# Attention outputs sent through device memory for normalising, maxima turned on VectorE, and K split in pairs: a gated cross-attention block

## The chip, the cores and the metric

The kernel runs on one core of a Trainium2 chip. The metric is the device time of one execution in microseconds; the kernel before took 659.16 us (median of three runs, 658.68 to 660.21).

## The reference

For 8 batch elements of 256 queries and 1601 context rows, all with 128 channels in float32, with 16 heads of 8 channels:

```python
q, k, v = split_heads(layernorm(x) @ Wq + bq), split_heads(ctx @ Wk + bk), split_heads(ctx @ Wv + bv)
attn = softmax(q @ k.T / sqrt(8) + mask)           # per head, over 1601 keys
x = x + tanh(g_xattn) * (merge_heads(attn @ v) @ Wo + bo)
h = gelu(lora_linear(layernorm(x), W_fc, b_fc, A_fc, B_fc))          # 128 -> 512
x = x + tanh(g_ffn) * lora_linear(h, W_proj, b_proj, A_proj, B_proj) # 512 -> 128
```

`lora_linear` uses the weights rounded to 8 bits and adds twice a product of rank 16. The attention output of a head is a sum of exponentials times values, divided by the sum of the exponentials; the maximum over the keys is subtracted ahead of the exponential.

## The kernel before

All five engines run their own programs and meet at semaphores. The work has three parts.

The first 94 us project context and queries to K, V and Q for all batch elements. K is cut into three bf16 parts (so that bf16 products keep the precision); the parts for later batch elements are made on GpSimd (`split_k`, L601: four operations on 128x1601 per element, one in each unit) and stored in memory by SP.

The main part is 32 units, u = 4 i + g: batch element i and group g of four heads. A unit has 13 steps, one for each tile of 128 keys (`unit`, L1461 on TensorE). In step t TensorE does in this order:

- `sweep2(t + 2)`, L1325: four bf16 matmuls (line 1346, "S2" below) that write the scores of key tile t+2, keys on partitions, into two of three PSUM banks (the ring, banks 4 to 6). Rows of the operands hold the negated maximum, so that PSUM has score minus maximum. It waits in `ring_free` for the exponentials that free its banks.
- chunks of scores of later units with queries on partitions, into PSUM banks 0 to 3 (`chunk`, L1281, matmuls in line 1298): 16 per unit and only for their maximum. A chunk waits until VectorE is through with the chunk two before. Three of the 13 steps have two chunks. In unit u, chunks 13 to 15 of unit u+1 and 0 to 12 of unit u+2 are done.
- the turns: a transpose by matmul of the next unit's maxima in step 3 (`turn_max`, L1320), of the last unit's output in step 4 (`turn_o`, L1369), and in group 0 the turn back of a batch element's normalised outputs in step 8 (`turn_back`, L1376) and the output projection in step 11 (`project_o`, L1383).
- `multiply_v(t)`, L1355: exponentials times values (line 1364), which sums over the 13 steps in bank 7. Each head takes 32 output partitions: 8 channels and, from a column of ones in `v_op`, the sum of the exponentials.

ScalarE takes the exponentials (line 898, two of 128x512 per step) and copies out of PSUM: the unit's output (`take_o`, L869, which step 0 of the next unit waits for), the turned output (L879), the turned maxima (L864), and per element L883 and L888. VectorE takes the maxima of the chunks (line 1041) and, when the 16 are done, their joint negated maximum (line 1048). GpSimd splits the turned maxima into three bf16 parts (`split_max`, L636), normalises the turned outputs (`normalise`, L659, with 1/x as a power of -1 on 128x8), spreads V, and does the second layernorm in group 1. SP stores the split maxima to memory and loads them back into row 0 to 2 of the query operands (`load_max`, L514; lines 520, 523), and brings each unit's K and Q operands (`load_unit`, L478: ten DMAs), V, and in group 0 the store and load of K (L421, L433).

The order on each engine is written out in the code; `ORDER` (L93) fixes which PSUM bank of the ring a step or turn gets. The last part (`feed_forward`, L1527) widens, applies the Gelu, narrows and stores each batch element. The outputs of the last batch element are normalised at its head.

## Time and profile before

| | |
|---|---|
| median of 3 runs | 659.16 us |
| profiled execution, its own time | 661.62 us |
| its span, first to last instruction | 659.3 us |
| mean granted TensorE clock | 0.984 of full |
| matmul busy | 622.4 us |
| VectorE busy | 549.2 us |
| ScalarE busy | 547.4 us |
| GpSimd busy | 278.1 us |
| DMA moved | 77.52 MB, mean 118 GB/s |

Busy time is time with an instruction under way; matmuls are pipelined, so that a busy TensorE need not be at its peak. Between about 114 and 565 us every batch element repeats the one before it to a few hundredths of a microsecond.

### The profile page before, as it was taken

The numbers are of one execution on the slowest core, as the hardware profiler recorded it, in microseconds if no ns is written. First come the engines' busy times: TensorE is split into PE (matmuls) and PEld (weight loads), VectorE is DVE, ScalarE is ACT, GpSimd is POOL, SyncE is SP. The second block draws the span as 40 slices with busy tenths as digits, with TensorE's granted clock in tenths as the row PEclk, the third lists the DMA queues.
The fourth block names the chain that finished last, engine by engine and source line by source line (L and its number), as shares of the span: only waits on it lengthen the run. The fifth ranks groups of instructions, "written<-read, shape, count | busy, mean of one in ns | idle before, by whom it ended". The sixth has DMA issues, their size and how long they took to land.

```text
span 659.3 us, 17025 instructions
## 1 busy us (share of the span) xinstructions
PE 622.4 (94%) x6822; PEld 268.3 (41%) x6822; DVE 549.2 (83%) x652; ACT 547.4 (83%) x1092; POOL 278.1 (42%) x490
## 2 busy tenths in 40 slices
PE   6979989999999999999999999999999999999998
PEld 4746543333333333333333333333333333333487
DVE  7966768999999999999999999999999999964041
ACT  5746658999999999999999999999999999996553
POOL 3045325564275428443834383438342722260100
PEclk9989989999999999999999999999999999998899
DMA  8999982454624262426342624262425242000001
GB/s 302 312 333 354 319 324 53 104 143 94 174 57 108 59 173 57 106 58 172 61 108 55 166 55 114 53 176 51 104 52 127 52 102 51 3 3 1 1 25 42
DMA packets 47354, 77.52 MB, mean 118 GB/s; under 512 B 9871, under 2 KB 32439, under 8 KB 47274
## 3 DMA queue, kind: packets, MB, share of 16 engines
q1 hardware_dynamic: 45140, 71.27, 40.7%
q10 hardware_dynamic: 2134, 5.14, 2.5%
q8 instruction: 56, 0.92, 0.6%
q14 instruction: 24, 0.20, 0.1%
HBM read 49.54 MB, written 26.53 MB: 115 GB/s over the span
## 4 chain that ended last, share of the span: by engine, by line
PE 58%; DVE 18%; ACT 8%; SPq 7%; issue 5%; DMA 4%; POOLq 0%; DVEq 0%; POOL 0%; ACTq 0%
PE ps L1364 24%; DVE mx_part L1041 16%; PE ps L1346 13%; PE ps L1298 12%; ACT pt L898 7%; PE ps L1404 2%; PE ps L1417 2%; SPq L438 2%; DMA k_scr<-mask_q 1%; PE ps L1323 1%; SPq L458 1%; DMA q_ops<-q_scr 1%; DMA q_scr<-q_first 1%; DVE mx_neg L1048 1%; PE ps L1386 1%
## 5 line engine op out<-in xcount | busy, mean ns | idle before, releaser
L1041 DVE TENSOR_REDUCE mx_part<-ps 128x2 f32<-128x800 f32 (+1 forms) x512 | 482.3, 988 | 44.8 <-PE ps L1298 34.4
L898 ACT ACTIVATE pt<-ps 128x512 f32<-128x512 f32 (+1 forms) x832 | 451.9, 596 | 54.1 <-PE ps L1346 40.8
L1364 PE MATMUL ps<-pt,v_op 128*32 128x256 f32 (+1 forms) x3328 | 269.7, 396 | 7.8 <-issue 7.8
L1298 PE MATMUL ps<-k_op,q_ops 54*128 54x400 bf16 (+1 forms) x1024 | 174.3, 337 | 0.4 <-DMA q_ops<-q_scr 0.4
L1346 PE MATMUL ps<-q_ops,k_op 54*128 54x256 bf16 (+1 forms) x1664 | 164.5, 276 | 6.1 <-ACT pt L898 1.8
L1364 PEld LDWEIGHTS ps<-pt,v_op 128*32 128x32 f32 (+1 forms) x3328 | 66.8, 108 | 102.3 <-ACT pt L898 52.4
L1346 PEld LDWEIGHTS ps<-q_ops,k_op 54*128 54x128 bf16 (+1 forms) x1664 | 57.1, 96 | 103.5 <-ACT pt L898 82.2
L1298 PEld LDWEIGHTS ps<-k_op,q_ops 54*128 54x128 bf16 x1024 | 49.5, 93 | 121.2 <-issue 59.7
L641 POOL CAST mx_bf<-mx_t 8x128 bf16<-8x128 f32 x32 | 9.0, 282 | 185.4 <-ACT mx_t L864 174.2
L663 POOL TENSOR_TENSOR o_inv<-work,one_neg 128x8 f32<-128x8 f32 x32 | 52.8, 1649 | 21.3 <-ACT work L879 18.7
L610 POOL CAST k_pool<-k_pool 128x1601 bf16<-128x1601 f32 x7 | 10.7, 1523 | 55.0 <-DMA k_pool<-k_scr 47.5
L1212 PE MATMUL ps<-w_qkv,work 128*128 128x128 f32 (+1 forms) x208 | 31.3, 291 | 0.1
L1212 PEld LDWEIGHTS ps<-w_qkv,work 128*128 128x128 f32 (+1 forms) x208 | 27.4, 197 | 9.7 <-issue 6.6
L1204 PE MATMUL ps<-work,w_qkv 128*128 128x512 f32 (+1 forms) x64 | 29.8, 549 | 1.4 <-ACT mask_q L794 0.6
L1195 PE MATMUL ps<-ident,work 128*128 128x128 f32 (+1 forms) x104 | 18.3, 291 | 9.1 <-DMA work<-in_ctx 4.1
L772 ACT ACTIVATE work<-ps 128x512 f32<-128x512 f32 (+1 forms) x32 | 16.2, 506 | 12.5 <-issue 5.7
L928 ACT ACTIVATE pt<-ps,b_fc 128x256 f32<-128x256 f32 x32 | 13.1, 476 | 13.3 <-PE ps L1404 13.1
L803 ACT ACTIVATE v_op<-ps 128x512 f32<-128x512 f32 (+1 forms) x32 | 16.5, 517 | 9.0 <-PE ps L1212 8.9
L616 POOL TENSOR_TENSOR k_pool<-k_pool 128x1601 bf16<-128x1601 f32 x7 | 22.8, 3250 | 0.1
L682 POOL TENSOR_TENSOR work<-work 128x64 f32<-128x64 f32 (+4 forms) x80 | 19.3, 241 | 6.3
L612 POOL TENSOR_TENSOR k_pool<-k_pool 128x1601 f32<-128x1601 f32 x7 | 21.1, 3017 | 0.1
L1195 PEld LDWEIGHTS ps<-ident,work 128*128 128x128 f32 (+1 forms) x104 | 12.3, 148 | 13.2 <-issue 6.6
(165 smaller groups left out, 442.9 us busy)
## 6 DMA issues: line engine op xcount, KB each, us to landing
k_scr<-k_pool SPq DMA_DIRECT2D x24, 400.2 KB, 5.5
k_op<-k_scr SPq DMA_DIRECT2D x64, 150.1 KB
k_op<-k_scr SPq DMA_DIRECT2D x64, 100.1 KB
v_scr<-v_op SPq DMA_DIRECT2D x8, 768.0 KB
q_ops<-q_scr SPq DMA_DIRECT2D x128, 48.0 KB
v_in<-v_scr SPq DMA_DIRECT2D x8, 768.0 KB
k_pool<-k_scr SPq DMA_DIRECT2D x7, 800.5 KB, 7.6
work<-in_ctx ACTq DMA_DIRECT2D x6, 768.0 KB
```

Source lines behind the costliest of these rows:

```text
L612: ins = nc.gpsimd.tensor_tensor(k32r, k32r, k_parts[:, 0, :], ALU.subtract)
L616: ins = nc.gpsimd.tensor_tensor(k_parts[:, 2, :], k32r, k_parts[:, 1, :], ALU.subtract)
L663: link(nc.gpsimd.tensor_tensor(o_inv[:, :, :], turned[:, :, :, HD], one_neg[:, :, :], ALU.pow))
L682: link(nc.gpsimd.tensor_tensor(part[:, :, 0:w], part[:, :, 0:w], part[:, :, w:2 * w], ALU.add))
L898: act.activation(pt[0:r, slot, hb * BANK:(hb + 1) * BANK], bank(step_bank(g, t, hb))[0:r, :], ACT.Exp).then_inc(exp_done, 1)
L1041: nc.vector.tensor_reduce(mx_part[:, g % 2, :, pr, qt, n], ps[:, 2 * (c % 2):2 * (c % 2) + 2, 0:hi - lo], AX.X, ALU.max).then_inc(s1_done, 1)
L1195: m = nc.tensor.transpose(bank(ctx_bank(n))[:, (t % 4) * P:(t % 4) * P + r], ctx_in[0:r, p, t, :], ident[0:r, 0:r])
L1204: nc.tensor.matmul(bank(5)[:, 0:hi - lo], w_qkv[:, 1, :], ctxT[:, p, lo:hi], start=True, stop=True).then_inc(k_ps, 1)
L1212: m = nc.tensor.matmul(bank(6)[0:r, (t % 4) * D:(t % 4 + 1) * D], ctxT[:, p, t * P:t * P + r], w_qkv[:, 2, :], start=True, stop=True)
L1298: m = nc.tensor.matmul(outs[hb], q1_op[half(hb, 0, KR), slot, pr, qt * P:(qt + 1) * P], kv_k[half(hb, 0, KR), slot, pr, lo:hi], start=(arm ...
L1346: m = nc.tensor.matmul(outs[hb][:, pr, :], kv_k[half(hb, 0, KR), slot, pr, t * P:t * P + r], q2_op[half(hb, 0, KR), slot, pr, :], start=(a ...
L1364: m = nc.tensor.matmul(bank(PV_BANK)[32 * h:32 * h + 32, 0:S], v_op[0:r, g, t, h, :], pt[0:r, (KT * g + t) % 4, (h % 2) * BANK + (h // 2) ...
```

## The change

The turns on TensorE go away.

Outputs: each unit's raw output (`o_raw`, heads on partitions, sums of exponentials as rows) is stored by SP to a new tensor in memory, `o_scr` (`store_o`, one DMA). The ones in `v_op` now fill eight columns, so that the sum of the exponentials stands in eight rows. When the four units of a batch element are stored, SP loads them back with eight DMAs (`load_o`, one for each of the 8 channels), which bring the numerators of all heads into one 128x256 tile and the denominators into another. VectorE inverts the denominators in one operation (`invert`, group 2, step 3, of the next batch element), GpSimd multiplies (`normalise`), and the projection uses `Wo` with its rows in the order of channel and head (`w_o2`, eight more loads). It is in group 2, step 9, and adding it to x and the second layernorm move to group 3.

Maxima: the joint maximum of unit u is taken behind the first chunk of unit u+1 in VectorE's order, and turned behind its second by VectorE's own transpose of 32x32 blocks, so that the turned maxima lie in four blocks of 32 partitions. GpSimd's splits run on 128x32 and not 8x128, and the store to memory is four DMAs and not one. TensorE's turn, ScalarE's copy and the bank in the ring go.

K: `split_k` runs two of its operations behind group 1 and two behind group 2, and none behind groups 0 and 3.

Tail: the store, loads, inversion, product and projection of the last batch element are placed between the feed-forward rounds of batch elements 1 to 3, and the loops are written out.

```diff
-    MX_STEP, O_STEP, OT_STEP, Y_STEP = 3, 4, 8, 11
+    INV_STEP, Y_STEP = 3, 9
@@ ORDER: the maxima's, outputs' and turned-back banks go
-            if t_ == MX_STEP:
-                ORDER.append(("m", g_))
-            if t_ == O_STEP:
-                ORDER.append(("o", g_))
-            if g_ == 0 and t_ == OT_STEP:
-                ORDER.append(("b",))
-            if g_ == 0 and t_ == Y_STEP:
+            if g_ == 2 and t_ == Y_STEP:
                 ORDER.append(("y",))
@@ SP
-                sp.dma_start(mx_scr[par], mx_bf[:, par, :, :]).then_inc(mx_stored, 16)
-                sp.wait_ge(mx_stored, 16 * (u + 1))
+                for a in range(P // 32):
+                    sp.dma_start(mx_scr[par, :, :, 32 * a:32 * a + 32], mx_bf[32 * a:32 * a + HG * QT, par, :, :]).then_inc(mx_stored, 16)
+                sp.wait_ge(mx_stored, 64 * (u + 1))
...
+            def store_o(u):
+                sp.wait_ge(o_done, u + 1 + 4)
+                if u % G == 0 and u >= 2 * G:
+                    sp.wait_ge(od_loaded, 16 * HD * (u // G - 1))
+                sp.dma_start(o_scr[u // G % 2, u % G], o_raw[:, u % 2, :]).then_inc(o_stored[u % 2], 16)
+
+            def load_o(n_):
+                for p in range(2):
+                    sp.wait_ge(o_stored[p], 16 * G // 2 * n_)
+                sp.wait_ge(oT_ready, n_)
+                heads = o_scr[(n_ - 1) % 2].rearrange("g (h n r) s -> (g h) n r s", h=HG, n=4)
+                for d in range(HD):
+                    sp.dma_start(od[NH * d:NH * (d + 1), :, :], heads[:, 0:2, d, :]).then_inc(od_loaded, 16)
...
-                    sp.wait_ge(o_done, G * i + g + 1)
+                    store_o(u - 1)
                     if g == 0:
                         sp.wait_ge(k_stored, 48 * (i + 1))
                     load_unit(i, g)
+                elif u:
+                    store_o(u - 1)
                 if u + 1 < G * B:
                     load_max(u + 1)
+                if u > G and u % G == 1:
+                    load_o(u // G)
...
+                if u == 1:
+                    load_wo()
@@ GpSimd
+            def normalise(n_):
+                pool.wait_ge(o_inv_ready, n_)
+                pool.wait_ge(y_ps, n_)
+                nc.gpsimd.tensor_tensor(oT, o_num, o_den, ALU.mult).then_inc(oT_ready, 1)
...
-                if g == 1:
+                if g == 3:
                     add_y(i)
...
-                normalise(u, (g - 1) % G)
...
+                if g == 2 and i:
+                    normalise(i)
-                if g == 1:
+                if g == 3:
                     center(i)
...
-                if i + 2 < B:
-                    split_k(i + 2, g)
+                if i + 2 < B and g in (1, 2):
+                    split_k(i + 2, 2 * g - 2)
+                    split_k(i + 2, 2 * g - 1)
@@ ScalarE
             def take_o(u, par):
                 act.wait_ge(pv_done, KT * (u + 1) + 4)
+                if u > 1:
+                    act.wait_ge(o_stored[par], 16 * (u // 2))
                 act.activation(o_raw[:, par, :], bank(PV_BANK)[:, 0:S], ACT.Copy).then_inc(o_done, 1)
...
-                    if t == O_STEP + LOOK:
-                        take_turned(i, g, ring_bank(("o", g)))
-                    if g == 0 and t == OT_STEP + LOOK:
-                        take_oT(i, ring_bank(("b",)))
-                    if g == 1 and t == Y_STEP + LOOK - KT:
+                    if g == 2 and t == Y_STEP + LOOK:
                         take_y(i, ring_bank(("y",)))
-                    if t == MX_STEP + LOOK and not (last and g == G - 1):
-                        take_max(G * i + g + 1, ring_bank(("m", g)))
@@ VectorE
+            def turn_max(u):
+                dve.wait_ge(mx_ready, u + 1)
+                if u > 1:
+                    dve.wait_ge(mx_split, 4 * (u - 1))
+                nc.vector.transpose(mx_t[:, u % 2, :], mx_neg[:, u % 2, :]).then_inc(mx_ev, 1)
+
+            def reduce_max(u):
+                if u > 1:
+                    dve.wait_ge(mx_ev, u - 1)
+                dve.wait_ge(s1_done, CHUNKS * (u + 1))
+                nc.vector.tensor_reduce(mx_neg[:, u % 2, 0:HG * QT], mx_part[...], AX.X, ALU.max, negate=True).then_inc(mx_ready, 1)
...
+                if c == 0 and u:
+                    reduce_max(u - 1)
+                if c == 1 and u:
+                    turn_max(u - 1)
+                if u == G * B - 1 and c == CHUNKS - 1:
+                    reduce_max(u)
+                    turn_max(u)
+
+            def invert(n_):
+                dve.wait_ge(od_loaded, 16 * HD * n_)
+                nc.vector.reciprocal(o_den, o_den).then_inc(o_inv_ready, 1)
...
+                    if g == 2 and t == INV_STEP and i:
+                        invert(i)
@@ VectorE, tail
-            normalise(B * G, G - 1, PV_BANK)
-            take_oT(B, PV_BANK)
-            take_x(2)
-            take_y(B, PV_BANK)
-            norm_last()
-            finish(0)
-            scale_last()
+            for b in range(B - 3):
+                take_x(b + 2)
+                finish(b)
+                if b == 1:
+                    invert(B)
+                    normalise_last()
+                if b == 2:
+                    take_y(B, PV_BANK)
+                    norm_last()
+                if b == 3:
+                    scale_last()
@@ TensorE, in a unit
-                    if t == MX_STEP and not final:
-                        ring_free(("m", g), i)
-                        turn_max(G * i + g + 1, (g + 1) % 2, ring_bank(("m", g)))
-                    if t == O_STEP:
-                        ring_free(("o", g), i)
-                        turn_o(G * i + g, (g - 1) % 2, ring_bank(("o", g)))
-                    if g == 0 and t == OT_STEP:
-                        ring_free(("b",), i)
-                        turn_back(i, ring_bank(("b",)))
-                    if g == 0 and t == Y_STEP:
+                    if g == 2 and t == Y_STEP:
@@ TensorE, tail
-                turn_o(B * G, 1, PV_BANK)
                 widen(1)
-                turn_back(B, PV_BANK)
-                turn_x(2)
-                narrow(0)
-                project_o(B, PV_BANK)
-                widen(2)
-                for b in range(1, B - 3):
+                for b in range(0, B - 3):
                     turn_x(b + 2)
                     narrow(b)
+                    if b == 2:
+                        project_o(B, PV_BANK)
                     widen(b + 2)
```

## Rows read from the trace of the kernel before

**Rows 1.** Busy time by stretch: stretch, length, PE, PEld, DVE, ACT, POOL, clock, DMA, GB/s.
```profile
178.00:242.50 64.50, 62.24 (x772) 22.77 (x772) 60.47 (x69) 59.39 (x119) 32.88 (x58) 1.00 0.43 98
```
**Rows 2.** Instructions in order of time, PE, one unit: start, us, engine, line, operation.
```profile
264.26 0.39 PE L1346 MATMUL ps<-q_ops,k_op 54*128 54x256 bf16 x4
264.89 0.27 PE L1323 MATMUL ps<-ident,mx_neg 128*8 128x128 f32 x1 [0.23 <-DVE mx_neg L1048]
...
265.66 0.34 PE L1298 MATMUL ps<-k_op,q_ops 54*128 54x400 bf16 x2
265.84 0.39 PE L1346 MATMUL ps<-q_ops,k_op 54*128 54x256 bf16 x4
...
266.33 0.44 PE L1373 MATMUL ps<-ident,work 128*128 128x128 f32 x2
...
267.41 0.39 PE L1346 MATMUL ps<-q_ops,k_op 54*128 54x256 bf16 x4
...
268.50 0.39 PE L1346 MATMUL ps<-q_ops,k_op 54*128 54x256 bf16 x4
...
271.06 0.34 PE L1298 MATMUL ps<-k_op,q_ops 54*128 54x400 bf16 x2
...
274.25 0.38 PE L1346 MATMUL ps<-q_ops,k_op 54*128 54x256 bf16 x4
```
**Rows 3.** The same view, ACT, the same unit.
```profile
265.67 0.25 ACT L864 ACTIVATE mx_t<-ps 8x128 f32<-8x128 f32 x1
...
267.85 6.67 ACT L898 ACTIVATE pt<-ps 128x512 f32<-128x512 f32 x12 [0.21 <-PE ps L1346]
```
**Rows 4.** The same view, PE, a turn back in group 0.
```profile
302.51 0.39 PE L1346 MATMUL ps<-q_ops,k_op 54*128 54x256 bf16 x4
...
303.01 0.44 PE L1380 MATMUL ps<-ident,work 128*128 128x128 f32 x2
...
304.08 0.39 PE L1346 MATMUL ps<-q_ops,k_op 54*128 54x256 bf16 x4
```
**Rows 5.** The chain that ended last: start, us, what.
```profile
180.41 3.70 DVE mx_part L1041 x4
```
**Rows 6.** Instructions in order of time, PE, tail.
```profile
625.99 0.44 PE L1373 MATMUL ps<-ident,work 128*128 128x128 f32 x2 [0.51 <-ACT work L869]
...
635.80 1.99 PE L1404 MATMUL ps<-v_op,w_fcT 128*128 128x256 f32 x8 [1.25 <-DVE v_op L1091]
```
**Rows 7.** The same view, DVE, the joint maximum and the next chunk.
```profile
280.40 0.19 DVE L1048 TENSOR_REDUCE mx_neg<-mx_part 128x8 f32<-128x32 f32 x1
280.50 0.98 DVE L1041 TENSOR_REDUCE mx_part<-ps 128x2 f32<-128x802 f32 x1
```
**Rows 8.** Single lines of VectorE: duration ns min/median/max, first and last start.
```profile
L1131 DVE RECIPROCAL inv_s<-inv_s x1: 165/165/165, 598.5 to 598.5; 128x2 f32<-128x2 f32 x1
L1056 DVE RECIPROCAL o_inv<-ps x1: 208/208/208, 626.5 to 626.5; 128x8 f32<-128x8 f32 x1
L1057 DVE TENSOR_TENSOR work<-ps,o_inv x1: 225/225/225, 626.8 to 626.8; 128x64 f32<-128x64 f32 x1
```
**Rows 9.** Instructions in order of time, DVE, a copy in the tail.
```profile
628.41 0.42 DVE L1063 COPY work<-ps 128x256 f32<-128x256 f32 x1 [1.41 <-PE ps L1380]
```
**Rows 10.** The same view, SP's DMA queue, two units and a K store.
```profile
267.98 0.28 SPq L520 DMA_DIRECT2D mx_scr<-mx_bf  x1
269.28 0.56 SPq L523 DMA_DIRECT2D q_ops<-mx_scr  x2
...
301.34 2.23 SPq L421 DMA_DIRECT2D k_scr<-k_pool  x3
...
316.34 0.28 SPq L520 DMA_DIRECT2D mx_scr<-mx_bf  x1
318.09 0.56 SPq L523 DMA_DIRECT2D q_ops<-mx_scr  x2
```
**Rows 11.** The page's DMA issues: out<-in, count, KB each, us to landing.
```profile
k_pool<-k_scr SPq DMA_DIRECT2D x7, 800.5 KB, 7.6
```

More of the change, by code:

```diff
@@ L219, in flamingo_block @@
         w0 = 0
-        oT = work[:, w0:w0 + S]
+        od = sb("od", [P, 2, S], fp32)
+        o_num, o_den = od[:, 0, :], od[:, 1, :]
+        w_o2 = work[:, w0:w0 + D]
         w0 = w0 + S
@@ L234, in flamingo_block @@
         o_raw = work[:, o_rest:o_rest + 2 * S].rearrange("p (b s) -> p b s", b=2)
-        o_q = work[:, o_rest + 2 * S:o_rest + 2 * S + QT * D].rearrange("p (t d) -> p t d", t=QT)
+        oT = work[:, o_rest + 2 * S:o_rest + 3 * S]
         blT_pj = sb("blT_pj", [RANK, D], fp32)
-        o_inv = sb("o_inv", [P, QT, HG], fp32)
         inv_s = sb("inv_s", [P, 4], fp32)
@@ L333, in flamingo_block @@
         o_done = sem("o_done")
-        o_turned = sem("o_turned")
-        o_norm = sem("o_norm")
-        oT_ps = sem("oT_ps")
+        o_stored = [sem(f"o_stored{p}") for p in range(2)]
+        od_loaded = sem("od_loaded")
+        wo2_loaded = sem("wo2_loaded")
+        o_inv_ready = sem("o_inv_ready")
         oT_ready = sem("oT_ready")
@@ L534, in load_ffn, with load_wo @@
                 sp.dma_start(a_pj, io["L0_ffn_A_proj"]).then_inc(weights_loaded, 16)
+            def store_o(u):
[10 more added lines that the diff above has]
+                    sp.dma_start(od[NH * d:NH * (d + 1), :, :], heads[:, 0:2, d, :]).then_inc(od_loaded, 16)
+            def load_wo():
+                for d in range(HD):
+                    sp.dma_start(w_o2[NH * d:NH * (d + 1), :],
+                                 io["L0_xattn_Wo"].rearrange("(h d) n -> d h n", d=HD)[d]).then_inc(wo2_loaded, 16)
             for u in range(G * B):
@@ L585, in _ @@
             nc.gpsimd.memset(half_neg[:, :], -0.5)
-            nc.gpsimd.memset(one_neg[:, :, :], -1.0)
             link(nc.gpsimd.memset(ones_m[:, :], 0.0))
@@ L592, in _ @@
             nc.gpsimd.memset(x_all[:, 0:QT, :], 0.0).then_inc(work_set, 1)
-            nc.gpsimd.memset(work[:, o_rest:o_rest + 2 * S + QT * D], 1.0).then_inc(work_set, 1)
+            nc.gpsimd.memset(oT, 1.0).then_inc(oT_ready, 1)
             def rstd_x(part):
@@ L627, in clear_v @@
                 link(nc.gpsimd.memset(v_op[:, lo:hi, :, :, :], 0.0))
-                link(nc.gpsimd.memset(v_op[:, lo:hi, :, :, HD:HD + 1], 1.0))
+                link(nc.gpsimd.memset(v_op[:, lo:hi, :, :, HD:2 * HD], 1.0))
             def spread_v(b, g):
@@ L845, in _ @@
                         take_q(b - 3, 7)
-                if n == MX_AT:
-                    act.wait_ge(mxT_ps, 1)
-                    act.activation(mx_t[:, 0, :], bank(7)[0:HG * QT, 0:P], ACT.Copy).then_inc(mx_ev, 1)
                 if n == MX_AT + 1:
                     act.wait_ge(mx_split, 4)
-                    act.dma_start(mx_scr[0], mx_bf[:, 0, :, :]).then_inc(mx_stored, 16)
+                    for a in range(P // 32):
+                        act.dma_start(mx_scr[0, :, :, 32 * a:32 * a + 32], mx_bf[32 * a:32 * a + HG * QT, 0, :, :]).then_inc(mx_stored, 16)
                 if n == MX_AT + 3:
-                    act.wait_ge(mx_stored, 16)
+                    act.wait_ge(mx_stored, 64)
                     for hb in range(2):
@@ L939, in link @@
                 dve.wait_ge(dve_chain, n[0])
-            for s_, d_ in ((pv_done, 4), (o_done, 4), (out_stored[0], 16), (out_stored[1], 16), (o_norm, 1), (out_ready, 1)):
+            for s_, d_ in ((pv_done, 4), (o_done, 4), (out_stored[0], 16), (out_stored[1], 16), (out_ready, 1)):
                 dve.sem_inc(s_, d_)
@@ L1304, in ring_free @@
                 n = PLACE[what] - RING
-                if isinstance(i, int) and i == B - 1 and ORDER[n] == ("m", G - 1) and n > 0:
-                    n -= RING
                 was, j = ORDER[n], (i if n >= 0 else i - 1)
@@ L1367, in multiply_v @@
                 m.then_inc(pv_done, 1)
-            def turn_o(u, par, bank_):
-                pe.wait_ge(o_done, u + 4)
-                for t in range(QT):
-                    m = nc.tensor.transpose(bank(bank_)[:, t * P:(t + 1) * P], o_raw[:, par, t * P:(t + 1) * P], ident[:, :])
-                m.then_inc(o_turned, 1)
-            def turn_back(n_, bank_):
-                pe.wait_ge(o_norm, G * n_ + 1 + 1)
-                for t in range(QT):
-                    m = nc.tensor.transpose(bank(bank_)[:, t * P:(t + 1) * P], o_q[:, t, :], ident[:, :])
-                m.then_inc(oT_ps, 1)
             def project_o(n_, bank_):
                 pe.wait_ge(oT_ready, n_ + 1)
+                pe.wait_ge(wo2_loaded, 16 * HD)
                 for t in range(QT):
-                    m = nc.tensor.matmul(bank(bank_)[:, t * D:(t + 1) * D], oT[:, t * P:(t + 1) * P], w_o[:, :],
+                    m = nc.tensor.matmul(bank(bank_)[:, t * D:(t + 1) * D], oT[:, t * P:(t + 1) * P], w_o2,
                                          start=True, stop=True)
```

91 lines of the change are left out of this document (20 added, 71 removed).

## The prediction

> **What bounds the kernel now.** First the busy times by stretch [rows 1]. Six stretches of 64.50 us, from 113.5 on, one for each batch element, are alike to 0.1 us (one is shown). In each the matmuls are busy for 62.2 of 64.5 us at full clock, VectorE for 60.5. Such busy times do not say who leads, so the second view is the order of the matmuls in one unit of work (one of the 32 pairs of batch element and group of four heads; 13 key tiles, "steps") [rows 2]. A step begins with four S2 matmuls (L1346), and I read the time from one such start to the next. The reader is to see three kinds.
>
> Plain steps take 1.09 us (267.41 to 268.50). This is a loop of latencies: the exponential starts 0.44 us after S2 (267.41 to 267.85) [rows 3], takes 0.60, and 0.06 later the next S2 starts, since three PSUM banks are shared by two-bank steps. Both halves of a pair are 1.09 us of ScalarE's row, so it has no room to make up for delays.
>
> Steps with a turn take about 0.49 more: 264.26 to 265.84, with the turn of the maxima (L1323, which also stood 0.23 for VectorE), is 1.58; 265.84 to 267.41, with the turn of the outputs (L1373), is 1.57 [rows 2]. In group 0 there is a third, the turn back (L1380): 302.51 to 304.08 is again 1.57 [rows 4].
>
> VectorE is the other half. Four chunk maxima in a row last 3.70 us [rows 5], one 0.98: a pitch of (3.70-0.98)/3 = 0.90 us. The 16 of a unit fill 14.5 of its 15.85 us, so once TensorE is quicker VectorE is late next. TensorE may write chunk c only when VectorE has finished chunk c-2.
>
> **Part by part: what is removed.**
> - Maxima turn on TensorE: 31 steps in the units go from 1.58 to 1.08 or 1.09. 31 x 0.50 = 15.5 us.
> - Turn of the outputs: 32 steps, 1.57 to 1.09. 32 x 0.48 = 15.4.
> - Turn back: 8 x 0.48 = 3.8.
> - The copies on ScalarE (three per unit) and the normalising on GpSimd go too; neither is at the end of a wait once the turns are gone, so nothing more for them.
> - Tail: the last outputs' normalising leaves the head of the feed-forward part. TensorE waits there 0.51 us for the copied output and 1.25 for VectorE [rows 6]. The second wait goes whole; of the first, most comes back, because the first down projection then stands for the Gelus. I take 1.6 us (bounds 0.5 and 2.3). The last store, eight loads, division and projection lie beside the feed-forward rounds of other batch elements and are needed only by the last.
>
> Sum removed: 15.5+15.4+3.8+1.6 = 36.3 us. What keeps its cost: the output projection (once per batch element, moved to group 2), and the stand at each unit's first value multiply.
>
> **What is added on VectorE.** (a) The final maximum is now issued behind the next unit's first chunk: it no longer stands for the chunk before it. Today the next chunk starts 0.10 us after it [rows 7]; so 0.10. (b) A 128x32 transpose, behind the second chunk. No such row. The bounds are 0.10 (the small reduction just named) and 0.40 (the two-source 128x64 operation takes 0.225 [rows 8], doubled for a slow path). I take 0.15, as it is nearest to the small operations' row.
>
> Do they reach TensorE? Chunk 1 of the unit is written at 265.66, chunk 7 at 271.06: 5.40 us later, and between them lies one turn step; without its turn, 4.92. VectorE needs, from chunk 1 being written to chunk 5 being finished, 0.39 (265.66 to the start of its maximum) + the transpose + 4 x 0.90 + 0.98 + 0.06 for the signal = 5.03 + 0.15. So TensorE will stand at chunk 7 for 5.18-4.92 = 0.26 us, in each of the 30 units that still write it: 7.8 us. The transpose comes through in full, the rest of VectorE's time does not.
>
> (c) The reciprocal. Before, GpSimd inverted 8 numbers per row for every unit; now VectorE inverts a 128x256 tile once per batch element, at step 3 of group 2, right ahead of that critical run of chunks. The rows: a reciprocal of 2 per row takes 165 ns, one of 8 takes 208 [rows 8]. 43 ns for 6 elements is 7.2 ns each, whereas an operation at one element per cycle with 64 per row takes 225 ns in all. So 165 + 254 x 7.2 = 1990 ns; behind a queue that is full, its pitch is about 1.9 us. Bounds: 0.42 us (one element per cycle, as VectorE's 128x256 copies in the tail [rows 9]) and 2.3. I take 1.9. Nothing hides it: it delays chunk 2 and all behind it, up to the stand at chunk 7. It counts where chunks follow, batch elements 1 to 6: 6 x 1.9 = 11.4 us. At element 7 VectorE has no chunks left.
> The Trainium skill, page "VectorE: DVE Perf Modes", section "Walkthrough: the 8-slice pipeline in each mode", says that Reciprocal divides iteratively with a repeat count of 8. By eight cycles an element, an estimate from that page is 2.1 us plus the fixed part, and six of them would make 13 rather than 11.4.
>
> **What is added on the queues.** The maxima of the next unit must be back in the operands by the S2 of step 11. Today: S2 of step 3 at 264.26, the copy of the turned maxima starts at 265.67 and ends at 265.92 [rows 3], store issued 267.98, loads 269.28 [rows 10], needed at 274.25: 10.0 us after step 3's S2. After the change the transposed tile is ready about 2.37 after that S2 (chunk 1 at 0.88, its maximum 0.39 later, 0.90, 0.2) and not 1.66: 0.7 later. The store is four DMAs and not one: three more issues at 0.28, 0.84 later. GpSimd's four splits I leave as they are. Loads then are issued at 5.0+0.7+0.8 = 6.6 to 7.1, and land, at a store's round trip of 1.30 (quiet) to 1.75 us (busy queue) [rows 10], at 8.1 to 8.9. The need is at 10.0-0.98+0.26 = 9.3. So 0.4 to 1.2 us of margin: hidden, but thinly.
>
> In group 1 it is not hidden, I think. The K store and load of 2 MB, which SP issues behind the maxima in group 0 (from 301.34) [rows 10], land over the next 9 to 10 us (K load 7.6 us to landing [rows 11]) and then the unit's own operands follow, 6 us of packets. They start 1.6 later in a unit that is 1.6 shorter and had 1.1 more (turn back and projection) before; so they reach some 3 us further into group 1, where the maxima queue behind them. I take 0.8 us late, bounds 0 and 2.5, for 6 elements: 4.8 us. The output's store and eight loads per batch element go behind the maxima and have more than a unit before the reciprocal asks for them; at nothing. K splitting by twos on GpSimd in groups 1 and 2 has idle GpSimd time to lie in: nothing. The start: three more DMA issues on ScalarE lie in its waits there (0 to 1 us lost, a matmul gained): nothing.
> The Trainium skill, page "DMA: Bandwidth & Descriptors", section "Anatomy of one DMA — SWDGE (gpsimd) path", puts a fixed 2 us on a DMA, mostly the write receipt. By two such round trips an estimate is 0.7 + 0.7 us more than mine, which just uses up the margin; the trace's own 1.30 to 1.75 decides here.
>
> **Sum.** Added 7.8+11.4+4.8 = 24.0, removed 36.3: 12.3 us less. The profiled span is 659.3 us (661.6 with what lies around it) and the median of the runs 659.2, so the median goes to about 647.
>
> **Rivals.**
> 1. The reciprocal runs at one element per cycle. For it: it is a plain one-input operation. Against: the slope of the two rows. It would then cost 6 x 0.4 = 2.4 instead of 11.4: 638.
> 2. Slower than before: the maxima come back late in every unit. Place: S2 of step 11; price: each us by which they miss 9.3 counts 30 times; it decides from 9.3 + 12.3/30 = 9.7, that is 1.2 us after my 8.5. For it: four stores in 64-byte pieces and two memory round trips in series, and a thin margin. Against: loads in 256-byte pieces are issued as quickly as one piece today. At 1.6 us later than 8.5 (10.1): 647 + 30 x 0.8 = 671.
> 3. The transpose is dear, 0.4 us: 30 x 0.25 more: 655.
> 4. The jam in group 1 does not form: 642.
>
> **Chances.** Forecast 0.55; rival 1 0.10; rival 2 0.12 (with three parts in four of it slower than 659); rival 3 0.10; rival 4 0.13. The likeliest's own range is 642 to 652. The range for 8 in 10 reaches to rival 1 and past rival 3: 636 to 660. A measurement here tells 0.2% (1.3 us) from no change. Faster 0.88, same 0.02, slower 0.10.
>
> **What the profile after would show.** S2 to S2 of steps 3 and 4 at 1.08 and 1.09, no row for a turn in the units; a RECIPROCAL of 128x256 at about 2.0 us, seven or eight of them; TensorE standing before chunk 7 about 0.26 us, and 2 us in group 2; a batch element at 4 x (15.85-0.98+0.26) + 0.65 (projection) + 1.9 + 0.8 = 63.9, or 63.0 where no K is loaded, against 64.5; no 1.25 us wait behind L1091 in the tail. Wrong would make it: a wait of S2 on the maxima's load in every unit, a reciprocal under 1 us, or a transpose over 0.4 us; and a clock that falls in another place, which the rows of before cannot foretell.

## The result and the profile after

The changed kernel takes 675.88 us (median of 4 runs, 669.66 to 677.25) against 658.92 us for the kernel before on the same chip (656.61 to 660.21): a ratio of 1.024, 95% interval 1.017 to 1.031. The prediction said 647.0 us, 636 to 660, and faster. It was wrong, in size and in sign. Its step that failed is the wait for the maxima in group 1: 0.8 us an element forecast, 2.3 to 3.0 measured, with a fall of the clock behind it that had no price. The profiled execution took 677.25 us (span 675.4) and is the longest of the four. Medians, here and below, are of all executions of a kernel; the ratios are of the means of those within 1.5% of its fastest.

What the change was to bring is there. TensorE after, in order of time, in unit 9 (to be laid beside [rows 2]):

```profile
253.99 0.39 PE L1346 MATMUL ps<-q_ops,k_op 54*128 54x256 bf16 x4
...
255.08 0.39 PE L1346 MATMUL ps<-q_ops,k_op 54*128 54x256 bf16 x4
...
256.17 0.39 PE L1346 MATMUL ps<-q_ops,k_op 54*128 54x256 bf16 x4
...
259.57 0.39 PE L1346 MATMUL ps<-q_ops,k_op 54*128 54x256 bf16 x4
...
260.85 0.39 PE L1346 MATMUL ps<-q_ops,k_op 54*128 54x256 bf16 x4
...
261.94 0.41 PE L1346 MATMUL ps<-q_ops,k_op 54*65 54x256 bf16 x4
...
266.16 0.39 PE L1346 MATMUL ps<-q_ops,k_op 54*128 54x256 bf16 x4 [2.81 <-DMA q_ops<-mx_scr]
...
269.17 0.63 PE L1346 MATMUL ps<-q_ops,k_op 54*128 54x256 bf16 x4
269.60 0.54 PE L1311 MATMUL ps<-k_op,q_ops 54*128 54x400 bf16 x2
270.07 1.08 PE L1364 MATMUL ps<-pt,v_op 128*32 128x256 f32 x8
271.08 0.61 PE L1346 MATMUL ps<-q_ops,k_op 54*128 54x256 bf16 x4
```

The first three lines are the starts of steps 3, 4 and 5: both steps last 1.09 us, where they took 1.58 and 1.57. Lines four and five are step 8 at 1.28 us, 0.2 over its 1.08 before. A unit with nothing else in it now lasts 15.07 us (235.22 to 250.29 from S2 to S2), against 15.85 before.

What follows is new. The S2 of step 11 should come 1.26 us behind 261.94 and comes at 266.16: TensorE stands for the load of the maxima. And behind the stand the same instructions are slower: four S2 matmuls 0.63 instead of 0.39, eight value multiplies 1.08 instead of 0.64. The busy times by stretch say what that is (stretch, length, then busy us of PE, PEld, DVE, ACT, POOL, granted clock, DMA share, GB/s; beside [rows 1]):

```profile
182.00:246.00 64.00, 59.60 (x714) 20.52 (x714) 58.18 (x70) 54.49 (x104) 23.94 (x51) 0.95 0.45 106
197.50:204.30 6.80, 6.34 (x56) 1.94 (x56) 3.26 (x4) 4.30 (x9) 0.00 (x0) 0.60 0.39 101
265.00:274.00 9.00, 7.84 (x66) 2.33 (x70) 4.36 (x5) 4.73 (x10) 0.00 (x0) 0.62 0.42 97
```

The granted clock, 1.00 in [rows 1], falls to about 0.6 in the stretches behind the stands: each holds 6.8 us at 0.5 (1.2 of 2.4 GHz). In units 0 to 30 of the kernel before, the clock was down once, near 100 us. Now it falls behind six of the stands: the five in group 1 and one in unit 1.

Who is late with the maxima? SP's queue, from unit 8 into unit 9 (start, us, line, transfer; beside [rows 10]):

```profile
242.59 2.77 SPq L515 DMA_DIRECT2D mx_scr<-mx_bf  x4
246.43 0.56 SPq L518 DMA_DIRECT2D q_ops<-mx_scr  x2
247.03 2.26 SPq L415 DMA_DIRECT2D k_scr<-k_pool  x3
249.39 1.07 SPq L427 DMA_DIRECT2D k_pool<-k_scr  x1
251.03 0.45 SPq L536 DMA_DIRECT2D o_scr<-work  x1
254.41 1.07 SPq L475 DMA_DIRECT2D k_op<-k_scr  x3
...
259.52 2.87 SPq L515 DMA_DIRECT2D mx_scr<-mx_bf  x4
263.94 0.87 SPq L518 DMA_DIRECT2D q_ops<-mx_scr  x2
```

The K store is issued at 247.03, behind unit 8's maxima. Then the queue is silent from 251.5 to 254.41, because the loads of a new batch element's operands wait until that K store has landed. They take until 259.4; only then come the stores of the maxima, and the loads at 263.94. The waits of both engines, and last SP's same wait in the kernel before (engine, line, waited for: us in total, times, longest):

```profile
PEld ps L1346 <- DMA q_ops<-mx_scr: 19.0, 16, 3.1
PE ps L1346 <- DMA q_ops<-mx_scr: 15.3, 10, 2.8
...
SPq L475 <- DMA k_scr<-k_pool: 16.4, 6, 3.2
...
SPq L544 <- DMA k_scr<-k_pool: 24.9, 6, 4.9
```

So SP stood for the K store in the kernel before as well, and longer; there the maxima still came in time. Nor does a K store alone make TensorE stand. Unit 24 stores K too, but has no K load behind it, as none is left to bring. SP's queue from there into unit 25:

```profile
520.19 2.26 SPq L415 DMA_DIRECT2D k_scr<-k_pool  x3
...
526.32 1.05 SPq L475 DMA_DIRECT2D k_op<-k_scr  x3
...
531.00 2.86 SPq L515 DMA_DIRECT2D mx_scr<-mx_bf  x4
```

The operands' loads begin 6.1 us behind the start of the K store and not 7.4, the maxima's stores are issued 7.4 us into the unit and not 9.2, and step 10 of unit 25 lasts 1.33 us. As far as this one unit shows, it takes the K store and the K load together to make the stand.

The four stores take 2.77 to 2.87 us to issue. The one DMA they replace took 0.28.

VectorE's new operations, by line (busy us, mean ns):

```profile
L1068 DVE RECIPROCAL od<-od 128x256 f32<-128x256 f32 x8 | 13.7, 1714 | 0.0
L1039 DVE STREAM_TRANSPOSE mx_t<-mx_neg 128x32 f32<-128x32 f32 x32 | 6.4, 202 | 0.0
```

Step by step the whole difference of the two spans (16.1 us) is found. I read all 13 steps of units 0 to 29 from S2 to S2. The plain pattern with its new costs is 466.1 us, where the same units took 486.4 before (2.1 of it slow steps in unit 0). On top come 17.6 us of stands in step 10 (2.26, 2.97, 2.38, 2.60 and 2.35 in units 5, 9, 13, 17 and 21, 1.58 and 1.45 in units 2 and 12, 2.0 in small ones), 2.9 in step 2 of unit 1, and 18.1 of slow steps, of which 2.4 are unit 0's and 15.7 lie behind the six stands. That gives 504.7 (+18.3). The last two units and the tail are 2.5 shorter (73.75 us against 76.23), the opening 0.3 longer.

In the opening something else is new. ScalarE, its instructions and its DMA issues:

```profile
81.43 0.73 ACTq L872 DMA_DIRECT2D mx_scr<-mx_bf  x1
...
82.21 4.29 ACTq L872 DMA_DIRECT2D mx_scr<-mx_bf  x3
86.54 0.60 ACT L794 ACTIVATE work<-ps 128x512 f32<-128x512 f32 x1 [4.49 <-issue]
```

ScalarE's program issues the four stores of the first unit's maxima, and its activations stand 4.49 us behind them; TensorE stood 2.29 us for ScalarE at 87.19.

### The profile page after: what moved, and what is told of

It is laid out like the page before. It is cut to its first block, busy times and chain, and to the rows that moved or that the text cites. A ratio compares the mean times of both kernels' runs of the same rounds, so it can differ in the third digit from the quotient of the medians.

```text
span 675.4 us, 16784 instructions
## 1 busy us (share of the span) xinstructions
PE 621.7 (92%) x6706; PEld 257.5 (38%) x6706; DVE 558.0 (83%) x691; ACT 532.7 (79%) x1020; POOL 209.6 (31%) x432
## 4 chain that ended last, share of the span: by engine, by line
PE 48%; DMA 14%; SPq 13%; DVE 11%; issue 8%; ACT 3%; POOL 1%; ACTq 1%; POOLq 0%; DVEq 0%
PE ps L1364 18%; PE ps L1311 9%; PE ps L1346 9%; DVE mx_part L1053 8%; SPq L515 5%; DMA mx_scr<-mx_bf 5%; DMA k_scr<-k_pool 5%; SPq L475 2%; PE ps L1225 2%; PE ps L1404 2%; PE ps L1217 2%; DMA q_ops<-mx_scr 2%; PE ps L1391 2%; ACT pt L901 1%; DVE od L1068 1%
## 5 line engine op out<-in xcount | busy, mean ns | idle before, releaser
L1364 PE MATMUL ps<-pt,v_op 128*32 128x256 f32 (+1 forms) x3328 | 278.8, 408 | 6.6 <-issue 6.6
L1311 PE MATMUL ps<-k_op,q_ops 54*128 54x400 bf16 (+1 forms) x1024 | 179.5, 347 | 15.0 <-DVE mx_part L1053 8.0
L1346 PE MATMUL ps<-q_ops,k_op 54*128 54x256 bf16 (+1 forms) x1664 | 169.8, 284 | 18.2 <-DMA q_ops<-mx_scr 15.3
L666 POOL CAST mx_bf<-mx_t 128x32 bf16<-128x32 f32 x32 | 6.7, 209 | 333.2 <-DVE mx_t L1039 319.5
L1404 PE MATMUL ps<-w_pjT,pt 128*128 128x128 f32 x128 | 16.0, 278 | 0.1
L658 POOL COPY v_op<-v_in 128x384 f32<-128x384 f32 x32 | 16.1, 502 | 0.1
```

The lines of the kernel that those rows point to most:

```text
L1311: m = nc.tensor.matmul(outs[hb], q1_op[half(hb, 0, KR), slot, pr, qt * P:(qt + 1) * P], kv_k[half(hb, 0, KR), slot, pr, lo:hi], start=(arm ...
L1346: m = nc.tensor.matmul(outs[hb][:, pr, :], kv_k[half(hb, 0, KR), slot, pr, t * P:t * P + r], q2_op[half(hb, 0, KR), slot, pr, :], start=(a ...
L1364: m = nc.tensor.matmul(bank(PV_BANK)[32 * h:32 * h + 32, 0:S], v_op[0:r, g, t, h, :], pt[0:r, (KT * g + t) % 4, (h % 2) * BANK + (h // 2) ...
L1404: m = nc.tensor.matmul(bank(4 + p)[:, t * D:(t + 1) * D], hT[:, p, c, t * P:(t + 1) * P], w_pjT[:, c, :], start=(c == 0), stop=(c == FC - 1))
```

## Experiments

My theory after the first look: the steps of the sum are about right, and the loss is one thing that it had at 0.8 us an element and that costs 2.3 to 3 us plus a clock that falls behind it. Rival A: the new round trip of the maxima is too long in itself, whatever is queued. Rival B: VectorE's added work sets the pace. Rival C: the clock falls for another reason than the stand. The nine kernels are called e1 to e9 in the order in which they stand here. e3 and e4 are the changed kernel with one edit each; the others add one edit after another to it.

**The K store a unit earlier.**

```diff
-                if u % G == 0 and 0 < u // G < B - 1:
-                    store_k(u // G + 1)
-                    if u // G + 2 < B:
-                        load_k(u // G + 2)
+                if u % G == G - 1 and u // G + 2 < B:
+                    store_k(u // G + 2)
+                if u % G == 0 and 0 < u // G and u // G + 2 < B:
+                    load_k(u // G + 2)
```

> The kernel after, with the K store issued one unit earlier (behind the maxima of group 3, not of group 0); the K load stays in group 0. Theory A (the K store's landing holds SP, so that the unit's operand loads and behind them the maxima of group 1 come 2.3 to 3.0 us late, and the clock halves behind that stand): the five stands of 2.3 to 3.0 us in step 11 of group 1 and the five half-clock stretches behind them go, 5 x 2.5 + 5 x 2.5 = 25 us, so 650 to 653 us. Theory B (the four-part store of the maxima and its round trip alone are too long, in every unit): the stands stay, over 668. Theory C (the clock halves because TensorE has less to do since the turns went, not because of the stand): the stands go but the half-clock stretches stay, 661 to 665.

Measured: 665.07 us (10 runs, 658.95 to 673.45), ratio to before 1.0035 (0.9993 to 1.0078). In units 5, 9, 13, 17 and 21 step 10 is at 1.26 to 1.85 us, and the clock does not fall behind any of them. The time is still over the expected 650 to 653. A new stand of 4.5 us appears in unit 4 (step 10 lasts 5.78), the one in unit 2 grows to 2.0, and the clock falls behind both. The first unit also begins at 101.21 us and not at 96.99. SP's queue there:

```profile
168.41 0.56 SPq L518 DMA_DIRECT2D q_ops<-mx_scr  x2
169.01 0.33 SPq L522 DMA_DIRECT2D a_fc<-in_L_ffn_A_fc  x1
...
171.41 1.44 SPq L528 DMA_DIRECT2D work<-in_L_ffn_W_proj  x1
...
173.37 2.37 SPq L415 DMA_DIRECT2D k_scr<-k_pool  x3
175.79 1.20 SPq L536 DMA_DIRECT2D o_scr<-work  x1
177.04 2.29 SPq L475 DMA_DIRECT2D k_op<-k_scr  x3
```

The feed-forward weights and the moved K store now meet in one unit, and the next unit's operands, which took 1.07 us to issue, take 2.29. So the stands in group 1 need the K store in its old place: this is shown. That it takes the K load behind it as well is seen in unit 25 alone.

**Unit 3's operands ahead of the maxima as well.**

```diff
+                if u == 0:
+                    sp.wait_ge(k32_stored[1], 32)
+                    first_rows(3)
+                    load_unit(0, 3)
                 if u + 1 < G * B:
                     load_max(u + 1)
...
-                if u == 0:
-                    sp.wait_ge(k32_stored[1], 32)
-                    first_rows(3)
-                    load_unit(0, 3)
```

> As e1, and in unit 0 SP brings unit 3's operands ahead of the maxima of unit 1 (the kernel after brings them behind, and TensorE stood 2.75 us for them in unit 1, then ran 6.8 us at half clock). Theory A: a further 2.8 + 2.5 us, so 645 to 648, and no half clock between 100 and 600 us but perhaps one behind unit 2, where the weights' eight loads and the Q store are ahead of the maxima. Theory B: as e1. Theory C: half-clock stretches stay at other places, above 655.

Measured: 661.68 us (10 runs, 657.29 to 667.69), ratio 1.0008 (0.9965 to 1.0050). Unit 1's stand is gone, as expected. But units 2 and 4 stand 2.3 and 4.6 us, and the clock falls behind both, so that the time is 14 us over the expected 645 to 648.

**TensorE kept busy while it stands.** Six float32 matmuls into the bank that the S2 will overwrite, ahead of the wait in every unit of group 1 of the changed kernel.

```diff
                 if t == KT:
+                    if g == 1:
+                        for _ in range(6):
+                            nc.tensor.matmul(bank(ring_bank(whats[1]))[:, 0:QT * D], ident[:, :], x_all[:, 0:QT, :].rearrange("p t d -> p (t d)"), start=True, stop=True)
                     pe.wait_ge(mx_loaded, 32 * (G * i + g + 2))
```

> The kernel after, and in group 1 ahead of the wait for the maxima in step 11 TensorE does six 128x256 float32 matmuls (2.6 us) into the ring bank that the next S2 overwrites. The stands stay as long as they were, but are filled. Theory A: five half-clock stretches behind them go, 12 us less (662 to 666), and the stand is not longer. Theory C: the clock halves all the same, 674 to 679. If filling costs more than the stand: batch elements 0, 6 and 7, where the stand is short, lose up to 2.6 us each, which adds up to 8 us; the profile tells these apart.

Measured: 675.02 us (674.22 to 676.58), ratio 1.0231 (1.0175 to 1.0286). Where unit 9's wait lies, and then the stretch behind step 2 of unit 1, whose stand was not filled (columns as above):

```profile
260.00:280.00 20.00, 18.43 (x212) 7.50 (x208) 16.98 (x20) 15.45 (x30) 8.03 (x12) 1.00 0.45 87
...
125.00:131.00 6.00, 5.76 (x58) 1.78 (x58) 4.29 (x7) 3.68 (x7) 2.85 (x7) 0.72 0.38 88
```

Behind unit 9's wait the clock stays at 1.00 and the two steps last 1.09 us each; in unit 1 it falls as before. In the changed kernel the granted clock over the run was 0.957, here 0.985. Rival C falls: the clock falls because TensorE stands. The time was to be 662 to 666, or up to 8 us more where the filling costs; it is that of the changed kernel, since the filling makes step 10 last 4.14 us in seven of the eight units of group 1 (5.25 in unit 21), also in those that would not have stood. So this run shows the cause of the fall but doesn't price it. The price is read in the changed kernel: the slow steps behind the stands of units 5, 9, 13, 17 and 21 add 2.6 us each.

The Trainium skill, page "TensorE: Matmul & The Clock Gate", section "Terms", puts the penalty of a lowered clock at about the time spent there times the part of the clock that is missing. By that 6.8 us at half clock would cost 3.4 us. Here it cost 2.6; likely, but not tried, because part of a step is spent waiting for ScalarE, whose pace does not change.

**VectorE without its long inversion.** Only 8 of the 256 columns of denominators are inverted, so the attention outputs are not normalised in the rest.

```diff
-                nc.vector.reciprocal(o_den, o_den).then_inc(o_inv_ready, 1)
+                nc.vector.reciprocal(o_den[:, 0:8], o_den[:, 0:8]).then_inc(o_inv_ready, 1)
```

> The kernel after, with only 8 of the 256 columns of the denominators inverted (the others are left as sums), so that the reciprocal takes 0.2 us and not 1.71. If VectorE's run of chunks is what TensorE waits for there (my step c), step 6 of group 2 falls from 2.74 to 1.25 us in elements 1 to 6: 6 x 1.5 = 9 us less, 665 to 668. If it is covered by something else, 674 to 677.

Measured: 668.14 us (four runs: 657.83, 667.58, 668.70, 669.85) against 660.22 for the kernel before on its chip. That is 7.9 us more, where the changed kernel was 17.0 more, but the four runs lie too far apart to carry a difference of 9 us. The trace carries it: step 6 of group 2 goes from 2.74 to 1.24 us in six elements. So the inversion costs TensorE 1.5 us six times, nearly its whole 1.71 us, and VectorE's run of chunks has no room, as predicted. Rival B is right for 9 us and not for the rest: unit 9 still stands (step 10 lasts 3.79, up to 272.10 us). What follows there is not what followed in the changed kernel:

```profile
270.00:280.00 10.00, 7.65 (x100) 2.71 (x100) 7.33 (x9) 7.19 (x15) 0.00 (x0) 1.00 0.38 88
```

The clock does not fall behind this stand of 2.5 us, nor behind one of 2.1 in unit 13; behind units 5, 17 and 21 it does. So a stand does not bring a fall each time. What VectorE's path is worth with the inversion elsewhere and a correct result is open: a kernel that divides on GpSimd was planned, and no run of it exists.

**The other transfers out of the first units.** On top of the first two edits: the second output weights in unit 0, q parts 2 and 3 in units 6 and 7, the feed-forward weights in unit 11.

```diff
-                if u in (1, 2):
-                    store_q(u + 1)
-                if u == 1:
+                if u in (6, 7):
+                    store_q(u - 4)
+                if u == 0:
                     load_wo()
-                if u == 3:
+                if u == 11:
                     load_ffn()
```

> K store a unit earlier and unit 3's operands ahead of the maxima, as in the two-part run before (661.7 us), and now SP's other transfers off the first units too: the second output weights in unit 0, q parts 2 and 3 in units 6 and 7, the feed-forward weights in unit 11. Theory (the loss is SP's queue: the maxima's DMAs stand behind large transfers, TensorE stands 2 to 5 us and is then granted half clock for 6.8 us): the stands of 3.51 us in unit 2 and 5.86 in unit 4 go down to a plain step, and with them the half clock at 153 and 187: (3.5-1.1)+(5.9-1.1)+2x2.5 = 12 us less, about 650 us. Rival (the maxima's round trip of four stores and two loads is itself too long, whatever else is queued): the same units still stand over 2 us and the time stays at 658 to 662.

Measured: 662.06 us (658.94 to 664.55), ratio 1.0013 (0.9983 to 1.0043). Units 2 and 4 stand no longer (1.26 and 1.85). But the time did not move, and the trace says why: step 10 of unit 7 lasts 3.00, of unit 8 4.97, of unit 12 4.62, with half clock behind the last two. The stands moved with the transfers. My expectation had only subtracted them.

**K of batch element 2 loaded in unit 0.**

```diff
             store_k(1)
-            load_k(2)
             leave(6)
...
-                if u % G == 0 and 0 < u // G and u // G + 2 < B:
+                if u % G == 0 and u // G + 2 < B:
                     load_k(u // G + 2)
```

> As e5_quiet_queue, and K of batch element 2 (0.8 MB) is loaded in unit 0 and not ahead of the first unit. Theory (the maxima's stores on ScalarE's queue block ScalarE while the DMA rings are full of K and V traffic): ScalarE's block of 6.7 us at 87 becomes under 4, unit 0 starts at 97 to 99 instead of 102, and the time is 3 to 5 us under e5's. Rival (the block is the cost of the issue itself, and no matter of the traffic): unit 0 starts where e5's does and the time is the same within 1 us.

Measured: 661.95 us (657.01 to 672.95), ratio 1.0011 (0.9979 to 1.0044). The expectation failed: ScalarE's three later stores take 4.83 us to issue, and the time is e5's. The 6.7 us that it starts from had been read in e2; in e5, with the K load in flight, they took 2.49. So the load of K does not decide how slow they are. The first unit begins at 98.67 and not at 100.32, but from trace to trace this start lies anywhere between 96.99 and 102.68. SP's queue in front of unit 8 shows the stand there:

```profile
223.72 4.32 SPq L432 DMA_DIRECT2D q_scr<-q_first  x6
228.09 2.34 SPq L415 DMA_DIRECT2D k_scr<-k_pool  x3
...
236.62 2.87 SPq L514 DMA_DIRECT2D mx_scr<-mx_bf  x4
241.40 0.56 SPq L517 DMA_DIRECT2D q_ops<-mx_scr  x2
```

A q store and a K store in a row put the unit's operands, and behind them the maxima, a few microseconds back: the loads are at 241.40 and the S2 that needs them was due near 240.1.

**One large transfer in a unit, V behind the maxima.** q parts 2 and 3 in units 2 and 14, the feed-forward weights in unit 25, and the V load behind the unit's maxima instead of ahead of its operands.

```diff
-                    if g == 2:
-                        sp.wait_ge(v_op_ready, G * i)
-                        load_v(i)
...
                     load_max(u + 1)
+                if u % G == G - 1 and u // G < B - 1:
+                    sp.wait_ge(v_op_ready, G * (u // G + 1))
+                    load_v(u // G + 1)
```

> As e6_quiet_prologue, but no unit gets two large transfers: q parts 2 and 3 go in units 2 and 14 (there 6 and 7), the feed-forward weights in unit 25 (there 11, with a K store), and the V load is issued behind the unit's maxima and not ahead of them. In e6 the stands had moved with these transfers to unit 7 (2.77 us), 8 (4.23) and 12 (4.08), with half clock behind two of them. Theory (each stand is a large transfer queued ahead of the maxima in one unit, whichever it is): those three steps go back to about 1.3 to 1.5 us and the two half clocks with them, 1.4+2.9+2.8+2x2.5 = 12 us less than e6's 662, about 650, and faster than the kernel before. Rival (the round trip is late in units 8 and 12 for the K store alone, or the time lies elsewhere): the stands of 3 to 5 us stay in two units at least, and the time within 4 us of e6's.

Measured: 695.68 us (690.88 to 702.0), ratio 1.051 (1.047 to 1.055): the slowest of all. The waits of the engines:

```profile
POOL v_op L657 <- DMA v_in<-v_scr: 70.0, 7, 11.1
PEld ps L1345 <- DMA q_ops<-mx_scr: 18.7, 19, 4.1
PEld ps L1363 <- POOL v_op L658: 17.4, 7, 3.4
```

The maxima's step in unit 7 is at 1.26, as expected, in units 8 and 12 at 2.26 and 2.88, where 1.3 to 1.5 had been expected. V now comes so late that GpSimd waits up to 11.1 us for it and TensorE stands at the first value multiply of seven batch elements, mostly with half clock behind it. I had changed two things at once, and the one that I took for free cost over 40 us, as the next kernel shows.

**V ahead again.** The last kernel with the V load in its old place. What it has of its own is then the place of three transfers (shown against the changed kernel):

```diff
-                if u in (1, 2):
-                    store_q(u + 1)
-                if u == 1:
+                if u in (2, 14):
+                    store_q(2 + u // G // 3)
+                if u == 0:
                     load_wo()
-                if u == 3:
+                if u == 25:
                     load_ffn()
```

> As e7_one_a_unit, but the V load is again issued ahead of the unit's own operands, as in e6: behind the maxima it came too late (GpSimd waited up to 11.1 us for it and TensorE stood 2 to 4 us at the first value multiply of each batch element). What is left against e6 is only that q parts 2 and 3 go in units 2 and 14 and the feed-forward weights in unit 25. Theory (each stand is a large transfer queued ahead of the maxima): unit 7, 8 and 12 stand no longer (e7 had 1.26 in unit 7), no half clock behind them: 12 us less than e6, about 650, faster than the kernel before by 1.5%. Rival (the K store alone is enough to make units 8 and 12 stand): 3 to 5 us in unit 8 and 12 again and 658 to 662.

Measured: 651.26 us (649.06 to 653.63), ratio 0.985 (0.982 to 0.988), where about 650 had been expected. Against e6 only the units of three transfers are other, and 10.7 us are gone. Step 10 of units 7, 8 and 12 lasts 1.26, 1.37 and 2.21 us. SP's queue in unit 8:

```profile
235.18 2.86 SPq L514 DMA_DIRECT2D mx_scr<-mx_bf  x4
239.11 0.56 SPq L517 DMA_DIRECT2D q_ops<-mx_scr  x2
```

and TensorE's wait in the whole run:

```profile
PEld ps L1345 <- DMA q_ops<-mx_scr: 8.6, 18, 1.0
```

No stand is over 1 us, 7.2 us of them are left in 18 units, and in units 0 to 30 no step is slowed by the clock. This kernel still has the same four stores and the same two trips to memory. So rival A is worth 7 us at most and not 20, and the queue's order makes the difference.

**The first stores from GpSimd's queue.** In the opening part GpSimd, which has just made the splits, issues the four stores; ScalarE keeps the two loads.

```diff
-                    act.wait_ge(mx_split, 4)
-                    for a in range(P // 32):
-                        act.dma_start(mx_scr[0, :, :, 32 * a:32 * a + 32], mx_bf[32 * a:32 * a + HG * QT, 0, :, :]).then_inc(mx_stored, 16)
+            pool.wait_ge(mx_split, 4)
+            for a in range(P // 32):
+                pool.dma_start(mx_scr[0, :, :, 32 * a:32 * a + 32], mx_bf[32 * a:32 * a + HG * QT, 0, :, :]).then_inc(mx_first, 16)
```

> As e8_v_ahead (651.3 us), and in the opening part the four stores of the first unit's maxima are issued from GpSimd's queue and not from ScalarE's (the two loads stay there). Theory (the issues hold ScalarE's instruction stream: 0.73 + 4.3 to 4.8 us at about 82 in the changed kernel, e6 and e8, behind which TensorE stands 2.3 to 2.8 us): ScalarE's idle time of 4.5 us there is gone, TensorE's stand with it, and the time is 2 to 5 us lower than e8's (646 to 649), by what the clock does behind the stand. Rival (the opening part waits for the DMA transfers themselves, so that it only moves the wait, or GpSimd's late maxima make the first S2 wait): no gain, or up to 3 us worse, with a wait of TensorE on the maxima's load at the first S2.

Measured: 644.42 us (642.59 to 646.21), ratio 0.976 (0.972 to 0.979). GpSimd's DMA issues in the opening:

```profile
82.39 2.52 POOL L757 DMA_DIRECT2D mx_scr<-mx_bf  x4 [0.31 <-POOL mx_bf L674]
```

and the busy times of the stretch of [rows 1], same columns:

```profile
178.00:242.50 64.50, 61.96 (x784) 21.77 (x780) 63.25 (x76) 58.97 (x113) 24.03 (x51) 1.00 0.47 115
```

The issue costs 2.52 us of GpSimd, which had nothing else to do, and ScalarE's idle time of over 4 us is gone. The time is 1.6 us below the expected 646 to 649. The two openings can be compared: the activation ahead of the stores starts at 85.55 in e8 and at 85.39 in e9, the next full one at 91.16 and at 86.74, and the first unit at 102.68 and at 98.69. But 4.45 us for the three later stores is not a fixed price on ScalarE. First e4's row, whose opening has the code of the changed kernel's, then e2's:

```profile
86.00 2.17 ACTq L872 DMA_DIRECT2D mx_scr<-mx_bf  x3
...
83.19 6.73 ACTq L872 DMA_DIRECT2D mx_scr<-mx_bf  x3
```

In the nine traces with the stores on ScalarE the issue of these three takes 2.17 to 6.73 us, and there is only one trace with them on GpSimd. In the main part TensorE is busy for 61.96 of 64.50 us, VectorE for 63.25 and no longer 60.47. VectorE is now the busier, at 98%; which of the two leads was not tried.

## Why the prediction was wrong, point by point

- **Removed terms: held.** Steps with a turn went to 1.08 and 1.09 us, and the last units with the tail gave 2.5 us. 36.3 us were predicted as removed. Measured are 484.3-466.1 = 18.2 us less in the plain pattern (484.3 is 486.4 without unit 0's slow steps), plus the added costs in it (6 and 9.6, below), plus 2.5 at the end: 36.3.
- **Term (b), transpose and chunk 7: held.** 0.2 us in place of 0.26 in each unit. The transpose takes 202 ns and its pitch (from the chunk before to the one behind it, 451.46 to 451.58 in a later run) is about 0.12, near the 0.15 taken.
- **Term (c), the reciprocal: 1.9 us predicted, 1.71 measured,** with 1.6 on the path (1.5 in step 6, 0.1 in step 8). The slope of 7.2 ns an element was really (1714-165)/254 = 6.1. Rival 1 fell. The Trainium skill's rule that the division repeats eight times ("VectorE: DVE Perf Modes", section "Walkthrough: the 8-slice pipeline in each mode") gave the right order of size and 0.4 us too much.
- **"In group 1 it is not hidden ... 0.8 us late, bounds 0 and 2.5": here it failed.** Five elements stood 2.3 to 3.0 us. I had the mechanism (K store, unit's operands, maxima in one queue) but reckoned by bandwidth, how far the packets reach. The trace of the changed kernel shows that SP itself waits, up to 3.2 us, until the K store has landed before it issues ten loads of 5 us, and that the maxima's own store has grown from 0.28 to 2.8 us behind them. The wait could be read in the trace of before (24.9 us in six). I also counted six elements: the sixth, without a K load, stood 0.07 us.
- **"Three more issues at 0.28, 0.84 later": failed.** Each of the four stores (8 rows of 64-byte pieces) takes about 0.69 us to issue, so 2.8 in all, 2.5 more than before. I had taken the price of a DMA from a row with another shape. The 1.7 us that were missing use up the margin of 0.4 to 1.2 us, and may be what leaves about 7 us of small stands in the best order of the queue. (My terms for the issue of the loads, 5.0, 0.7 and 0.8, also add to 6.5 and not to 6.6 to 7.1; that changes nothing here.)
- **The clock: not priced.** The prediction named a clock that falls elsewhere as a thing that would make it wrong and gave it no sum. Six stands, 15.5 us in sum, drew six falls of 6.8 us each, which cost another 15.7 us.
- **"Three more DMA issues on ScalarE lie in its waits": failed in its reason.** They held ScalarE for 4.5 us and TensorE for 2.3. In the changed kernel's profile the first unit began only 0.3 us later all the same. That was its luck: in e3 and e4, with the same code in the opening, it began at 100.04 and 101.17, 3.4 and 4.5 us later than before. And with the stores on GpSimd's queue (e9) the median was 6.8 us lower than without (e8), 4.3 in the profiled spans, of which 4.0 lie in the opening.
- **Unit 1, step 2 (2.9 us): not seen.** Unit 3's operands are issued behind the maxima of unit 1, as in the kernel before, where nothing stood. Ahead of the maxima (e2) the stand is gone. Whether the lost turns or the longer issue of the stores made it was not tried.

Together: against the sum the stands are 20.5 and not 4.8, the clock adds 15.7 and 0.3 more in unit 0, the other terms are 3.6 better (1.8 each in the transpose and the inversion), and the opening is 0.3 longer. On the profiled run's 649.3 (661.6-12.3) that is 15.7+15.7+0.3-3.6+0.3 = 28.4 us more: 677.7, and 677.25 was measured. Rival 2 had the right sign and nearly the size (671) but the wrong place: it said every unit, and it was one in four, with no clock in its price. So its size is in part luck.

Open: why the three later stores on ScalarE's queue take 2.17 us to issue in one trace, as long as three on SP, and up to 6.73 in another (the K load in flight does not decide it); when the clock falls behind a stand and when not; and how much of the residual 7 us in e8 and e9 is the form of the four stores: a store in one piece was not tried.

## What to carry to other kernels

When a tuned kernel sends one more small, urgent transfer through a queue, write down everything that the queue issues ahead of it in the worst unit, with each wait on a landing and each issue time by shape, and not the mean unit. A change forecast to gain 12 us lost 17 by that, and gained 10 (651.3) once no unit had two large transfers ahead of the urgent one, 15 (644.4) with the opening's stores moved too. And price a stand of TensorE like these (2.3 to 3 us) at up to twice its length: the clock fell behind each of the six in the changed kernel, though not behind two of the five in group 1 of e4.

## What the runs showed of the hardware that I had not expected

- Four store DMAs of 8 rows in 64-byte pieces take 2.77 to 2.87 us to issue from SP; the same 6 KB as one DMA takes 0.28 [rows 10].
- A DMA issued in ScalarE's program holds its activations: 4.49 us idle ahead of 86.54 for three of these stores. Over nine traces these three took 2.17 to 6.73 us to issue. From GpSimd four took 2.52 us in the one trace there is.
- In the changed kernel each of the six stands of TensorE of 2.3 to 3 us is followed by 6.8 us at half clock, which costs 2.6 us of time. With dummy matmuls in its place the clock stays at 1.00. In e4 two stands of 2.1 and 2.5 us have no fall behind them, and in e2 one of 4.6 us has 10.2 us at half clock, from 187.4 on.
- A float32 reciprocal of 128x256 on VectorE takes 1714 ns, 6.1 ns an element of a row.
